# Keys scattered into the score stacks by transfers instead of transposes, and attention in pairs of heads with filler matmuls

## The chip, the cores and the metric

The kernel runs on the 8 cores of one Trainium2 chip. Each core computes 256 of the 2 x 1024 tokens, and no core waits for another. The time of a run is the device time of the slowest core, in microseconds (us). Times inside a trace count from the first instruction of core 3, the slowest core of the profiled execution.

## The reference

Four layers follow each other on x (2 x 1024 x 256), each with a conditioning vector of 64 values. Cut to what matters:

```
# layer 0: RMSNorm, gated GELU feed-forward with quantised activations, residual
# layer 1: adapter whose weights are generated from the conditioning vector, residual
# layer 2, attention (16 heads of 16 dimensions, 1024 keys):
n = gamma * rmsnorm(x) + beta
q, k, v = split(n @ W_q.T), split(n @ W_k.T), split(n @ W_v.T)
attn = softmax(0.25 * q @ k.T)
x = x + alpha * ((attn @ v) @ W_o.T)
# layer 2, feed-forward: x + alpha * (silu(n @ gate.T) * (n @ hidden.T)) @ out_w.T
# layer 3: layer norm with a conditioned shift
```

## The kernel before

The program is written by hand, one list of instructions for each engine, with semaphores between them; their order is the order in the code. A core holds all 1024 tokens of its batch row (its own 256 first), because it needs the keys and values of all of them. The tokens go through layers 0 and 1 in 8 tiles of 128, and from the adapter on in three parts (`SUBS`): part 0 has tiles 0 to 3, parts 1 and 2 have two tiles each.

float32 products that have to be exact are made of two halves, high and low, in the type float32r: `passes` issues high*high, low*high and high*low. So a projection of two tiles, or of 512 columns, is a run of 6 or 12 matmuls.

Attention needs the scores twice. The first time (queries on the output partitions, `units` of kind "M", L1184) only the maximum of each row is taken, by VectorE (L906). The negated maximum is then written into the query tile `QT` as one more dimension beside a row of ones in the keys, so that the second pass (keys on the partitions, L1342) gives scores minus maximum, and ScalarE takes their exponential out of PSUM (L659) into `PT`, which TensorE multiplies by the values (`weigh`, L1231). Both passes read stacks: `KS` and `QS` hold, for each of 8 pairs of heads, one head in partitions 0 to 63 and the other in partitions 64 to 127 (`SLOT`), in each slot the query or key in halves (high, low, high, and the row of maxima or ones).

Before, keys leave the projection with tokens on the partitions: ScalarE copies the high half (L524) and the values (L526), VectorE makes the low half (L798). `turn` then transposes them on TensorE (L1152), and ScalarE (L542), once VectorE (L805), copies 512 columns of the turned stack from PSUM to `KS` or `QS`. `TURNS` lists 20 turns, 16 of keys and 4 of queries.

A maximum unit before is one head and 512 scores of each query row (or two query tiles by 256). 24 of them are placed before the exponentials (`first`, `second`, `last` for pairs 0 and 1, `ahead` for pairs 2 and 3), the other 40 beside them, in the steps of 4 groups of two pairs. A "T" unit turns the queries again once the maxima of a pair are written, "O" and "W" turn the outputs, and the group's exponentials wait for its T. 64 exponentials of 512 columns run through 4 banks.

GpSimd splits weights into halves (L392, L393), computes reciprocal roots (L383, L384) and fills constants. SyncE issues every transfer.

## Time and profile before

| what | value |
|---|---|
| time, three executions | 232.29, 234.06 and 234.53 us, median 234.06 |
| span of the profiled execution, slowest core (3) | 231.8 us |
| spans of the 8 cores | 222.0 to 231.8 us |
| TensorE busy | 202.7 us, 87% of the span |
| VectorE, ScalarE, GpSimd busy | 142.6, 107.2 and 59.2 us |
| first score matmul of the second pass | 155.38 us |
| last `weigh` starts | 198.88 us |

The profiled execution has no time of its own on record, only its span; the median of the three timed executions lies 2.3 us above that span, and a time is made of a span by adding these 2.3 us. Busy times are those of one engine; what sets the time is the chain of waits, which changes engine from stage to stage.

### The profile page before, as it was taken

The numbers are of one execution on the slowest core, as the hardware profiler recorded it, in microseconds if no ns is written. First come the engines' busy times: TensorE is split into PE (matmuls) and PEld (weight loads), VectorE is DVE, ScalarE is ACT, GpSimd is POOL, SyncE is SP. The second block draws the span as 40 slices with busy tenths as digits, with TensorE's granted clock in tenths as the row PEclk, the third lists the DMA queues.
The fourth block names the chain that finished last, engine by engine and source line by source line (L and its number), as shares of the span: only waits on it lengthen the run. The fifth ranks groups of instructions, "written<-read, shape, count | busy, mean of one in ns | idle before, by whom it ended". The sixth has DMA issues, their size and how long they took to land.

```text
span 231.8 us, 3871 instructions; the slowest of 8 cores (222.0 to 231.8 us)
## 1 busy us (share of the span) xinstructions
PE 202.7 (87%) x1529; PEld 146.0 (63%) x1529; DVE 142.6 (62%) x265; ACT 107.2 (46%) x217; POOL 59.2 (26%) x60
## 2 busy tenths in 40 slices
PE   4953799999999996997599989999999997989990
PEld 3931677766665762785488657666565644559990
DVE  2622599276757571999746876778988821046554
ACT  2124622162221420356367656568868798622110
POOL 1002000022001301644250250029999500010003
PEclk9977599999999997999899997999999999999998
DMA  4999999999879996000000089100000000000001
GB/s 93 240 203 277 238 384 273 353 297 301 253 95 338 342 324 234 3 0 0 0 3 0 13 190 322 69 0 0 3 1 3 0 3 0 3 0 0 3 0 45
DMA packets 7937, 28.42 MB, mean 123 GB/s; under 512 B 1008, under 2 KB 2480, under 8 KB 5616
## 3 DMA queue, kind: packets, MB, share of 16 engines
q1 hardware_dynamic: 7920, 28.19, 41.9%
q8 instruction: 12, 0.20, 0.3%
q14 instruction: 5, 0.04, 0.1%
HBM read 27.92 MB, written 0.26 MB: 122 GB/s over the span
## 4 chain that ended last, share of the span: by engine, by line
PE 55%; DMA 16%; DVE 15%; ACT 7%; issue 3%; SPq 2%; POOL 1%; POOLq 0%; DVEq 0%; ACTq 0%
PE PS L1019 11%; DMA ring<-in_genT 9%; DMA RAW<-in_upT 8%; PE PS L980 7%; PE PS L1184 6%; PE PS L1231 6%; PE PS L1386 5%; PE PS L1152 4%; PE PS L1038 4%; DVE NM L906 3%; ACT PT L659 3%; PE PS L1342 3%; PE PS L1060 2%; DVE wuL L694 1%; ACT QTS L566 1%
## 5 line engine op out<-in xcount | busy, mean ns | idle before, releaser
L906 DVE TENSOR_REDUCE NM<-PS 128x1 f32<-128x512 f32 (+1 forms) x64 | 41.4, 685 | 10.7 <-PE PS L1184 10.6
L659 ACT ACTIVATE PT<-PS 128x512 f32<-128x512 f32 x64 | 33.9, 618 | 4.9 <-PE PS L1342 4.7
L1019 PE MATMUL PS<-upH,HH 128*128 128x512 f32 x64 | 23.3, 447 | 7.3 <-ACT upH L551 4.6
L1184 PE MATMUL PS<-KS,QS 64*128 64x256 f32 (+1 forms) x96 | 24.5, 374 | 1.4 <-DVE NM L906 0.9
L559 ACT ACTIVATE HID<-PS,st 128x512 f32<-128x512 f32 x16 | 10.9, 688 | 30.6 <-PE PS L1019 23.9
L383 POOL TENSOR_SCALAR st<-st 128x4 f32<-128x4 f32 (+2 forms) x8 | 1.5, 192 | 87.4 <-ACT junk L475 29.1
L813 DVE SCALAR_TENSOR_TENSOR HID<-PS,st,HID 128x512 f32<-128x512 f32 x16 | 11.9, 747 | 18.0 <-PE PS L1019 18.0
L1019 PE MATMUL PS<-upH,HL 128*128 128x512 f32 x64 | 21.0, 411 | 0.0
L1019 PE MATMUL PS<-upL,HH 128*128 128x512 f32 x64 | 20.9, 409 | 0.0
L1038 PE MATMUL PS<-ring,cond 128*32 128x256 f32 x256 | 17.6, 400 | 3.0 <-DMA ring<-in_genT 3.0
L1184 PEld LDWEIGHTS PS<-KS,QS 64*128 64x128 f32 x96 | 13.6, 192 | 9.8 <-issue 5.8
L1019 PEld LDWEIGHTS PS<-upH,HH 128*128 128x128 f32 x64 | 11.7, 204 | 12.8 <-ACT upH L551 6.1
L1231 PE MATMUL PS<-PT,VS 128*32 128x256 f32 x256 | 17.1, 385 | 1.5 <-ACT OTS L647 1.1
L1342 PE MATMUL PS<-QS,KS 64*128 64x256 f32 x128 | 17.1, 311 | 0.9 <-ACT PT L659 0.9
L1019 PEld LDWEIGHTS PS<-upH,HL 128*128 128x128 f32 x64 | 13.0, 203 | 3.2
L1342 PEld LDWEIGHTS PS<-QS,KS 64*128 64x128 f32 x128 | 11.9, 185 | 4.5 <-ACT PT L659 2.5
L1019 PEld LDWEIGHTS PS<-upL,HH 128*128 128x128 f32 x64 | 12.5, 197 | 3.4 <-DVE upL L723 0.4
L1038 PEld LDWEIGHTS PS<-ring,cond 128*32 128x32 f32 x256 | 7.1, 112 | 10.3 <-DMA ring<-in_genT 4.5
L566 ACT ACTIVATE QTS<-PS 128x1024 bf16<-128x1024 bf16 x8 | 8.2, 1024 | 11.1 <-PE PS L1050 11.1
L1231 PEld LDWEIGHTS PS<-PT,VS 128*32 128x32 f32 x256 | 6.8, 109 | 7.4 <-ACT PT L659 2.8
L542 ACT ACTIVATE KS<-PS 128x512 fp32r<-128x512 f32 x15 | 8.8, 597 | 5.3 <-PE PS L1152 5.1
L723 DVE TENSOR_TENSOR upL<-RAW,upH 128x1024 fp32r<-128x1024 f32 x4 | 4.9, 1224 | 10.2 <-ACT upH L551 10.2
(195 smaller groups left out, 417.8 us busy)
## 6 DMA issues: line engine op xcount, KB each, us to landing
ring<-in_genT SPq DMA_DIRECT2D x16, 1024.0 KB, 10.4
RAW<-in_upT SPq DMA_DIRECT2D x4, 512.0 KB, 12.3
ghRaw<-in_ghT SPq DMA_DIRECT2D x4, 512.0 KB, 10.1
XTR<-in_xT SPq DMA_DIRECT2D x2, 512.0 KB, 15.2
X<-in_x SPq DMA_DIRECT2D x2, 512.0 KB, 20.0
downRaw<-in_downT SPq DMA_DIRECT2D x1, 1024.0 KB, 21.3
ooRaw<-in_outT SPq DMA_DIRECT2D x1, 1024.0 KB, 13.4
qkvRaw<-in_qkvT SPq DMA_DIRECT2D x1, 768.0 KB, 11.0
```

Of the source, the lines that this page charges most:

```text
L559: nc.scalar.activation(HID[:, t % 2, half * W:(half + 1) * W], PS[:, (2 * u) % 3, :], ACT.Gelu, scale=rs0[:, t:t + 1]).then_inc(gelu_made, 1)
L566: nc.scalar.activation(QTS[:, v % 2, :, :].rearrange("p f n -> p (f n)"), PSB[:, 0:FF], ACT.Copy).then_inc(qt_read, 1)
L659: nc.scalar.activation(PT[:, e % PTS, :], PS[:, EXP_BANKS[e % 4], :], ACT.Exp, scale=0.25).then_inc(exp_made, 1)
L813: nc.vector.scalar_tensor_tensor(h, PS[:, (2 * u + 1) % 3, :], rs0[:, t:t + 1], h, ALU.mult, ALU.mult).then_inc(hid_made, 1)
L906: nc.vector.tensor_reduce(dst, src, AX.X, ALU.max, negate=True).then_inc(s1_read[bank], 1)
L980: mm = nc.tensor.matmul(dst, stationary[a], moving[b_], start=(first and n == 0), stop=(last and n == 2))
L1019: mm = nc.tensor.matmul(PS[:, n % 3, :], (HH, HL)[a][c][:, k, cols], (upH, upL)[b_][:, k, w:w + W], start=(a, b_, k) == (0, 0, 0), stop=(b ...
L1038: mm = nc.tensor.matmul(PS[32 * j:32 * j + 32, 4 + d // PIECES, 0:D], cond2[:, 32 * e:32 * e + 32], ring[:, d % RING, first:first + D], st ...
L1184: mm = nc.tensor.matmul(PS[:, bank, cols], QS[rows, p, P * a:P * a + P], KS[rows, p, keys], start=True, stop=True)
L1231: mm = nc.tensor.matmul(PS[32 * h:32 * h + 32, 7, 0:OWN], VS[:, kt, 4 * g + h, :], PT[:, (4 * J + h) % PTS, OWN * kk:OWN * kk + OWN], star ...
L1342: mm = nc.tensor.matmul(PS[:, EXP_BANKS[(e + j) % 4], OWN * kk:OWN * kk + OWN], KS[rows, p, P * kt:P * kt + P], QS[rows, p, :], start=True ...
L1386: mm = nc.tensor.matmul(PS[:, 5 + f % 3, OWN * vg:OWN * vg + OWN], (ghH, ghL)[a][:, k, ws], (A5H, A5L)[b_][:, k, :], start=(a, b_, k) == ( ...
```

## The change

The key projection is turned round: the weights are the stationary operand and the tokens stream, so that `PS` holds key dimensions on the partitions and 512 (part 0) or 256 tokens in the columns. GpSimd splits the key weights in an order of columns that puts dimension d of pair p on partition 8d + p. ScalarE copies the high half to `KH`, VectorE makes `KL`, and `scatter_keys` moves them into `KS` with one transfer for each of three rows of a slot (high, high, low): six transfers for each part of the tokens, three for the first heads of the pairs on SyncE's queue, three for the second heads in ScalarE's program, on its own queue. The row of ones is filled by GpSimd over all of `KS` before (`key_ones`). The 16 turns of keys, their 16 copies and the fills of `KT` are gone; 4 turns of queries are left.

Values come in four projections of two tiles (`PROJ`), and the order of projections is K, K, V, Q, V, K, V, K, V.

A maximum unit now is a pair of heads in two banks, and VectorE reduces 1024 columns at once: 32 units instead of 64. 20 of them come before the exponentials, since `AHEAD` is 6, and 12 beside them. Behind each of the last 16 of those 20, TensorE runs three matmuls of 512 columns whose result nobody reads (`fill`). An exponential is one pair and 1024 columns, 32 instead of 64, through two pairs of banks. T turns the queries of two pairs. GpSimd no longer waits for the turns before it splits `ghRaw`.

```diff
-PTS = 8
+PTS = 4
...
+PROJ = (("K", 0, 0, 0), ("K", 0, 1, 1), ("V", 0, 0, 5), ("Q", 0, 0, 7), ("V", 0, 2, 5),
+        ("K", 1, 0, 7), ("V", 1, 4, 5), ("K", 2, 0, 4), ("V", 2, 6, 6))
...
+TURNS = ((0, 0, 0), (2, 1, 1), (4, 0, 0), (6, 1, 1))
...
-EXP_BANKS = (4, 5, 6, 3)
+EXP_BANKS = (3, 5)
+PLACES = (2, 0)
...
-AHEAD = 2
-BESIDE = 8 * EARLY + 4 * AHEAD + EARLY
+AHEAD = 6
+BESIDE = 4 * EARLY + 2 * AHEAD + 1
...
+    return [("M", p, q, c) for c in chunks for q in ((0, 1) if SUBS[c][1] == 4 else (-1,))]
...
+    turn = [("T", g, 0, 0) for g in range(GRP)]
+    steps = [[m[2][:1], m[2][1:], [], m[3][:1], [], m[3][1:], [], turn[1:2] + m[4][:1]],
+             [[], m[4][1:] + [("O", 0, 0, 0)], [], m[5][:1], [], m[5][1:], [], turn[2:3] + m[6][:1]],
+             [[], m[6][1:] + [("O", 1, 0, 0)], [], m[7][:1], [], m[7][1:], [], turn[3:]],
+             [[], [("W", 0, 0, 0)], [], [("O", 2, 0, 0)], [], [], [], []]]
+    return first, second, last, ahead, turn[:1], steps
...
+        def scatter_keys(engine, u, j, part):
+
+            first, n = SUBS[u]
+            tokens = slice(P * first, P * (first + n))
+            for r in ((0, 1), (2,))[part]:
+                engine.dma_start(KS[SLOT * j + r:SLOT * j + SLOT:4, :, tokens].bitcast(F32),
+                                 (KH, KL)[part][:, j, tokens].bitcast(F32)).then_inc(k_in[u], 16)
...
+            sp.wait_ge(ks_ones, RING)
+            for u in range(NS):
+                sp.wait_ge(high_made, KEYS_MADE[u])
+                scatter_keys(sp, u, 0, 0)
+                sp.wait_ge(low_made, KEYS_MADE[u])
+                scatter_keys(sp, u, 0, 1)
...
+            def key_ones(s):
+                gp.wait_ge(gen_mm, 2 * PIECES - RING + s + 1)
+                nc.gpsimd.memset(KS[:, 2 * s:2 * s + 2, :].bitcast(F32), 1.0).then_inc(ks_ones, 1)
+
+            for s in range(RING - 1):
+                key_ones(s)
+            for k in range(KD):
+                hi, lo = (w[:, k, 0:D].rearrange("c (j d p) -> c j d p", j=2, d=DH) for w in (qkvH, qkvL))
+                halves(hi, lo, qkvRaw[:, k, 0:D].rearrange("c (p j d) -> c j d p", j=2, d=DH))
+            halves(qkvH[:, :, D:], qkvL[:, :, D:], qkvRaw[:, :, D:]).then_inc(qkvw_ready, 1)
+            key_ones(RING - 1)
...
-            gp.wait_ge(turn_mm, len(TURNS))
...
+            def scatter(u, part):
+                act.wait_ge((high_made, low_made)[part], KEYS_MADE[u])
+                scatter_keys(act, u, 1, part)
+
             projected(0)
+            projected(1)
+            act.wait_ge(ks_ones, RING)
+            scatter(0, 0)
             x1_high(3)
-            query_high()
+            projected(2)
+            scatter(0, 1)
+            projected(3)
             affine(1)
             relu(2)
-            projected(2)
-            projected(3)
-            squares2(2)
             projected(4)
             projected(5)
+            scatter(1, 0)
+            squares2(2)
+            scatter(1, 1)
             turned(0)
-            affine(2)
             projected(6)
             turned(2)
+            affine(2)
             projected(7)
-            turned(3)
-            turned(4)
+            scatter(2, 0)
             projected(8)
-            for n in range(5, 8):
-                turned(n)
+            scatter(2, 1)
...
+                    bank = EXP_BANKS[e % 2]
+                    nc.scalar.activation(PT[:, e % PTS, :], PS[:, bank:bank + 2, :].rearrange("p b n -> p (b n)"),
+                                         ACT.Exp, scale=0.25).then_inc(exp_made, 1)
...
+                            src = PS[:, bank:bank + 2, :].rearrange("p j (q n) -> p j q n", q=OT)
...
+            def fill(count, bank):
+                for _ in range(count):
+                    nc.tensor.matmul(PS[:, bank, :], qkvH[:, 1, 0:P], qkvH[:, 0, 0:W], start=True, stop=True)
...
             project(0)
+            project(1)
             turn_x1(3)
-            project(Q_UNIT)
+            project(2)
+            project(3)
             turn_normed(1)
             adapter_down(2)
-            project(2)
-            project(3)
+            project(4)
             adapter_up(2)
-            project(4)
             project(5)
             turn(0)
             turn(1)
-            turn_normed(2)
             project(6)
             turn(2)
-            turned_stacks(1)
+            turn(3)
+            turn_normed(2)
+            turned_stacks(len(TURNS) - 1)
+            pe.wait_ge(k_in[0], 96)
             units(first_units[:2])
             project(7)
-            units(first_units[2:4])
-            turn(3)
-            turn(4)
             project(8)
...
+            units(first_units[2:])
+            pe.wait_ge(low_made, 4)
+            for n, u in enumerate(ahead_units + second_units + last_units):
+                if n == len(ahead_units):
+                    pe.wait_ge(k_in[1], 96)
+                if n == len(ahead_units + second_units):
+                    pe.wait_ge(k_in[2], 96)
+                units([u])
+                fill(3, 7)
             units(before)
+            pe.wait_ge(low_made, 5)
+            pe.wait_ge(v_made, 4)
             for g in range(GRP):
+                for s in range(8):
+                    e = 8 * g + s
+                    I, p = s // 2, 2 * g + s % 2
+                    if s == 0:
+                        t = turned_at["T", g]
+                        pe.wait_ge(s1_read[unit_place(t)], place_uses(t))
+                    if e >= 2:
+                        pe.wait_ge(exp_made, e - 1)
+                    for kk in range(2):
+                        kt = 2 * I + kk
+                        for j in range(2):
+                            rows = slice(SLOT * j, SLOT * j + SLOT)
+                            mm = nc.tensor.matmul(PS[:, EXP_BANKS[e % 2] + j, OWN * kk:OWN * kk + OWN],
+                                                  KS[rows, p, P * kt:P * kt + P], QS[rows, p, :],
+                                                  start=True, stop=True)
+                            if kk == 1:
+                                mm.then_inc(s2_mm, 1)
+                    if s % 2 and 4 * g + I >= 1:
                         weigh(4 * g + I - 1)
                     units(steps[g][s])
```

The order of instructions, on TensorE from the adapter of the last part to the first maxima. `AH_119` is part 0's input, `AH_120` and `AH_121` those of parts 1 and 2, `XN_115` the normed tokens of part 2, QT and KT the query and key tiles. Before:

```order
L1152 MATMUL PS<-identF,QT 128x128 x4
L1152 MATMUL PS<-identF,KT 128x128 x4
L1107 MATMUL PS<-identF,XN_115 128x128 x4
...
L1152 MATMUL PS<-identF,KT 128x128 x4
L1184 MATMUL PS<-KS,QS 128x512 x2
...
L1184 MATMUL PS<-KS,QS 128x512 x2
L1152 MATMUL PS<-identF,KT 128x128 x8
```

Now:

```order
L1183 MATMUL PS<-identF,QT 128x128 x8
...
L1183 MATMUL PS<-identF,QT 128x128 x8
L1135 MATMUL PS<-identF,XN_115 128x128 x4
L1222 MATMUL PS<-KS,QS 128x512 x4
L1008 MATMUL PS<-AH_121,qkvH 128x256
...
L1008 MATMUL PS<-qkvH,AL_124 128x256
L1222 MATMUL PS<-KS,QS 128x512 x6
L1190 MATMUL PS<-qkvH 128x512 x3
L1222 MATMUL PS<-KS,QS 128x512 x2
```

The first maxima stood between key turns and projections; now all four query turns and the turn of part 2's normed tokens stand ahead of them, two units stand alone, and the rest follow behind both projections of part 2, each with its fillers.

ScalarE from the first projection on, before (R is the adapter's activation, A the affine input of part 1):

```order
L524 ACTIVATE KT<-PS 128x16x32
L526 ACTIVATE VS<-PS 128x16x16
L483 ACTIVATE T1H_100<-PS 128x512
L533 ACTIVATE QT<-PS 128x32x16 x2
L510 ACTIVATE A_117<-PS,VEC 128x256 x2
L494 ACTIVATE R_106<-PS,bdv 128x256
L524 ACTIVATE KT<-PS 128x16x32
L526 ACTIVATE VS<-PS 128x16x16
L524 ACTIVATE KT<-PS 128x16x32
L526 ACTIVATE VS<-PS 128x16x16
L502 ACTIVATE junk,st<-X 128x256 x2
```

Now:

```order
L557 ACTIVATE KH<-PS 128x512 x2
L333 DMA KS<-KH 16x8x512 x2
L521 ACTIVATE T1H_100<-PS 128x512
L560 ACTIVATE VS<-PS 128x32x16
L333 DMA KS<-KL 16x8x512
L566 ACTIVATE QT<-PS 128x512 x2
L548 ACTIVATE A_117<-PS,VEC 128x256 x2
L532 ACTIVATE R_106<-PS,bdv 128x256
L560 ACTIVATE VS<-PS 128x32x16
L557 ACTIVATE KH<-PS 128x2x256
L333 DMA KS<-KH 16x8x256 x2
L540 ACTIVATE junk,st<-X 128x256 x2
```

The second key projection, three transfers and the first values now stand ahead of the query copies, and the next key copy and two transfers ahead of the squares of part 2 (junk).

VectorE ahead of the exponentials, before and now, from the split of part 2's input (the low halves of the last tiles apart):

```order
L906 TENSOR_REDUCE NM_63<-PS 128x1 [waits s1_mm] x3
L906 TENSOR_REDUCE NM_63<-PS 128x2 [waits s1_mm] x6
L881 TENSOR_REDUCE QT<-NM_63 128x2x2 [waits s1_read2]
L906 TENSOR_REDUCE NM_63<-PS 128x2 [waits s1_mm] x2
L881 TENSOR_REDUCE QT<-NM_63 128x2x2 [waits s1_read2]
```

Now:

```order
L939 TENSOR_REDUCE NM_63<-PS 128x2 [waits s1_mm] x14
L939 TENSOR_REDUCE NM_63<-PS 128x2x2 [waits s1_mm] x3
L914 TENSOR_REDUCE QT<-NM_63 128x2x2 [waits s1_read0]
L939 TENSOR_REDUCE NM_63<-PS 128x2x2 [waits s1_mm]
L914 TENSOR_REDUCE QT<-NM_63 128x2x2 [waits s1_read1]
```

The two writes of negated maxima (L881, now L914), for which the first T waits, stood behind 16 reductions of 512 columns; now they stand behind all 20 of 1024 columns.

## Rows read from the trace of the kernel before

**Rows 1.** The page, busy time: us, share of the span, instructions.

```profile
PE 202.7 (87%) x1529; PEld 146.0 (63%) x1529; DVE 142.6 (62%) x265; ACT 107.2 (46%) x217; POOL 59.2 (26%) x60
```

**Rows 2.** Two stretches: length, busy us and instructions by engine, clock, DMA share, GB/s.

```profile
117.00:155.40 38.40, 36.97 (x204) 27.05 (x204) 26.53 (x52) 24.45 (x52) 8.82 (x13) 0.96 0.31 90
155.40:200.00 44.60, 41.57 (x469) 24.99 (x467) 28.46 (x54) 37.42 (x76) 26.86 (x17) 1.00 0.01 2
```

**Rows 3.** The chain of waits, 116 to 200 us: start, duration, what.

```profile
116.93 1.50 PE PS L980 x6
118.86 1.45 PE PS L980 x12
...
129.39 0.66 PE PS L1107 x4
...
131.87 0.43 PE PS L1184 x2
...
150.43 0.59 PE PS L1152 x4
...
155.38 0.59 PE PS L1342 x7
...
169.21 0.37 PE PS L1190 x2
...
198.88 1.07 PE PS L1231 x16
```

**Rows 4.** Instructions by line and form, 116 to 156 us: busy us, mean ns | idle.

```profile
L1152 PE MATMUL PS<-identF,KT 128*128 128x128 f32 x64 | 10.9, 303 | 0.0
L906 DVE TENSOR_REDUCE NM<-PS 128x1 f32<-128x512 f32 x16 | 10.7, 688 | 4.9 <-PE PS L1184 4.9
L542 ACT ACTIVATE KS<-PS 128x512 fp32r<-128x512 f32 x15 | 8.8, 597 | 5.3 <-PE PS L1152 5.1
```

**Rows 5.** ScalarE in order of time: start, us.

```profile
120.33 1.09 ACT L533 ACTIVATE QT<-PS 128x512 fp32r<-128x512 f32 x2 [0.51 <-PE PS L980]
121.31 1.03 ACT L510 ACTIVATE A<-PS,VEC 128x256 f32<-128x256 f32 x2
122.21 0.49 ACT L494 ACTIVATE R<-PS,bdv 128x256 f32<-128x256 f32 x1
...
125.88 0.42 ACT L502 ACTIVATE junk<-X 128x256 f32<-128x256 f32 x1 [0.63 <-DVE X L771]
...
155.66 4.03 ACT L659 ACTIVATE PT<-PS 128x512 f32<-128x512 f32 x8
```

**Rows 6.** SyncE's issues (start, us), and a transfer's time to landing from the page.

```profile
46.72 0.89 SPq L328 DMA_DIRECT2D biasU<-in_bduT  x1
131.47 0.33 SPq L357 DMA_DIRECT2D woRaw<-in_woT  x1
```

```profile
woRaw<-in_woT SPq DMA_DIRECT2D x1, 256.0 KB, 3.4
```

**Rows 7.** VectorE in order of time: start, us.

```profile
107.62 1.22 DVE L820 TENSOR_REDUCE st<-HID 128x1 f32<-128x1024 f32 x1
...
155.53 3.25 DVE L906 TENSOR_REDUCE NM<-PS 128x1 f32<-128x512 f32 x5 [0.32 <-PE PS L1184]
```

**Rows 8.** Line L1342 in 196.90 to 196.96 us: durations, first and last start.

```profile
L1342 PE MATMUL PS<-QS,KS x2: 381/382/382, 196.9 to 196.9; 64*128 64x256 f32 x2
```

**Rows 9.** The page: a ScalarE copy of 1024 columns, busy and mean ns.

```profile
L566 ACT ACTIVATE QTS<-PS 128x1024 bf16<-128x1024 bf16 x8 | 8.2, 1024 | 11.1 <-PE PS L1050 11.1
```

**Rows 10.** VectorE and GpSimd around 93 us, in order of time.

```profile
93.42 3.70 DVE L694 TENSOR_TENSOR wuL<-wu,wuH 128x256 fp32r<-128x256 f32 x1
```

```profile
93.32 3.52 POOL L393 TENSOR_TENSOR qkvL<-qkvRaw,qkvH 128x1536 fp32r<-128x1536 f32 x1
101.39 0.19 POOL L383 TENSOR_SCALAR st<-st 128x4 f32<-128x4 f32 x1 [4.55 <-ACT junk L502]
...
102.64 2.34 POOL L422 MEMSET VS<- 128x2048 f32 x1
```

More of the change, by code:

```diff
@@ L107, in attention_plan, with unit_kinds, unit_place, unit_bank @@
     m = {p: maxima(p, (1, 2) if p < EARLY + AHEAD else (0, 1, 2)) for p in range(EARLY, PAIRS)}
[L109 to L130 removed]
+    turn = [("T", g, 0, 0) for g in range(GRP)]
[4 more added lines that the diff above has]
+    return first, second, last, ahead, turn[:1], steps
+def unit_kinds():
+    first, second, last, ahead, before, steps = attention_plan()
+    return [u[0] for u in first + ahead + second + last + before + [u for g in steps for s in g for u in s]] + ["O", "W"]
+KINDS = unit_kinds()
+def unit_place(n):
+    if n < BESIDE:
+        return n % 2
+    return int(KINDS[n] == "M")
+def unit_bank(n):
+    return PLACES[unit_place(n)]
+def unit_signals(n):
+    return sum(2 if KINDS[m] == "M" else 1 for m in range(n + 1))
+def place_uses(n):
+    return sum(unit_place(m) == unit_place(n) for m in range(n + 1))
 def build(nc, xT, x, condT, smallW, upT, downT, genT, bddT, wdT, wuT, bduT, bd, bu,
@@ L1367, in _ @@
             pe.wait_ge(xb5_made, 1)
-            for n in range(unit[0] - 3, unit[0]):
-                pe.wait_ge(s1_read[unit_bank(n)], bank_uses(n))
+            pe.wait_ge(s1_read[0], place_uses(unit[0] - 1))
             for i in range(OT):
```

365 lines of the change are left out of this document (142 added, 223 removed), and 4 rows, old and new, of the table TURNS.

## The prediction

> **What bounds the kernel now.** I read the page first. TensorE is busy 87% of the span and every other engine at most 62% [rows 1], but that busy time holds the pipelined tail of each matmul, so it doesn't say that matmuls alone set the time. I then cut the span where the change begins and where the exponentials begin and end [rows 2]. The reader is to see that both stretches touched by the change, 38.4 and 44.6 us, have a full-looking TensorE, a VectorE at 26.5 and 28.5 us, and a ScalarE that rises from 24 to 37 us. The chain of waits gives the dates [rows 3]: projection from 116.9 us, first maxima at 131.9, first scores of the second pass at 155.4, last product with the values at 198.9. In between, the key turns stand on the chain again and again, each 0.59 for four transposes. So the first stretch is bound by TensorE's list, in which turns and maxima alternate, and VectorE waits 4.9 us there for score matmuls [rows 4]. The second is a coupling of TensorE and ScalarE with neither full. Outside these two stretches the change touches only GpSimd's fills and splits.
>
> **What is removed.** 64 transposes of keys, 10.9 us of modelled busy time [rows 4]; by the chain it is 16 x 0.59 = 9.4 us of TensorE's list. 15 of the 16 copies of turned keys on ScalarE lie in rows 4, 8.8 us busy. The question is what is late once they are gone.
>
> **The projections, in order of time.** A run of 6 matmuls by 512 takes 1.50, one of 12 by 256 takes 1.45 [rows 3]; the columns are the same in sum before and after, so the projections cost nothing new, only their order does. Before, the query projection was second and its copies began at 120.3, the affine of part 1 at 121.3, the adapter activation at 122.2 [rows 5]. Now K, K and V stand before Q: Q ends two runs later, at 120.3 + 2 x 1.4 = 123.1. ScalarE's query copies take 1.09, the affine 1.03, the activation 0.49 [rows 5]: 125.6, which is 3 us later than before. The three transfers that ScalarE issues ahead of that fall between 120.5 and 123, where it waits for TensorE anyway; they cost nothing up to about 0.5 us each. VectorE then makes the low half of the activation (until 126.3) and the input halves of part 1 (127.6), TensorE runs the key projection of part 1 (1.45, until 129.2), ScalarE copies its high half (129.8), issues two transfers and only then does the squares of part 2. What an issue costs on ScalarE no row shows. SyncE's are 0.33 for 256 KB and 0.89 for 128 KB behind others [rows 6]; the lower end is 0, if the issue is handed off at once, the upper 0.89. I take 0.45, near the free-standing one. Squares at 130.8, then, against 125.9 before [rows 5].
>
> From the squares to the turn of part 2's normed tokens it took 125.9 to 129.4, 3.5 us, before [rows 3, 5]: 134.3 now. After that turn (0.45) TensorE waits for the fourth query stack, whose copy on VectorE stands behind the normed tokens: 135.3 for the first maximum unit, against 131.9. That is a new wait of 3.4 us, with 133.5 to 137.5 as bounds (issues at 0 or 0.89 in the three that lie on this path, the fourth stack hidden or not).
>
> **The landing of the keys** isn't that wait by my sum. 256 KB landed 3.4 us after issue when alone [rows 6]; six of them are issued from 120.5 to 123, and even if they share one transfer's rate, 6 x 3.4 = 20 us from 120.5 is the upper bound (141), while overlapping fully they land by 127. I take 130, since transfers in the trace overlap (0.31 DMA share with 90 GB/s in that stretch, rows 2). The Trainium skill, page DMA: Bandwidth & Descriptors, section Issuing engines are not separate DMA queues, says that transfers issued by ScalarE and SyncE run on the same 16 engines and interleave, so that a second issuer saves only sequencer time; by that the second queue takes three issues off SyncE and moves them to ScalarE, and the sum stays as it is. No row here has a transfer of ScalarE.
>
> **Maxima before the exponentials.** The first reduction starts at 135.8 and ends at 137.0. VectorE splits part 2's input (until 138.4), does unit two (139.5), and then waits, since both projections of part 2 stand ahead of unit three on TensorE: 138.4 + 2 x 1.45 + 0.5 = 141.8. From there it has 18 units without a pause. Five reductions of 512 columns take 3.25, so one each (3.25 - 0.69)/4 = 0.64; one of 1024 took 1.22 alone [rows 7]. I take 1.16 in a row (0.64 is about 0.11 fixed and 0.53 for 512 columns), with 1.07 and 1.28 as ends. 18 x 1.16 = 20.9: 162.7. Two writes of maxima, the T of four transposes (0.59), its copy on ScalarE (0.6) and latencies: first scores of the second pass at 164.4, against 155.4: **+9.0 us**. Of the 20 units only 8 belong to pairs 0 and 1, which the exponentials wait for; 12 are work that could be done beside them, and this is where most of the 9 us lies.
>
> **The fillers** cost nothing as long as VectorE covers them: three at 1.5/6 = 0.25 each are 0.75, and a unit's matmuls are one pass of 512 columns for both heads, since two heads in different rows of the array start together [rows 8], 0.25. That makes 1.0 against 1.16. If that cover goes (two heads one after the other, 1.25), the stretch grows by 16 x 0.1 = 1.4 us. The clock was 0.96 there and 1.00 in the next stretch [rows 2], so the fillers have little to give back: at most 4% of the stretch, off the path if VectorE bounds it.
>
> **The exponentials.** Eight of 512 columns take 4.03, so 0.49 each in a row [rows 5]; a copy of 1024 takes 1.02 alone [rows 9], hence 0.95 in a row with latency, 1.9 for two. TensorE does for two: two score groups at 0.43, one `weigh` at 1.0, the next scores only after that, so ScalarE waits as long as the extra units of the odd steps take. These are 11 maximum units at 0.3, three T at 0.59, three O and one W at 0.37 [rows 3]: 6.6 us. An O waits for ScalarE's copy of the outputs, which now stands behind one exponential more, 0.7 twice. With the start (0.5) and the last `weigh` (1.0): 16 x 1.9 + 6.6 + 1.4 + 1.5 = 39.9 us, against 44.6 now [rows 2]: **-4.7 us**. The ends: all extra units hidden gives 33.3 (-11), none of the coupling gone 43 (-1.6). The nearer row is the 37.4 us of ScalarE busy now, which the wider exponentials lower by 64 x 0.49 - 32 x 0.95 = 1 us; that speaks against the lower end.
>
> **GpSimd.** Four fills of 2048 columns at 2.34 [rows 10] are 9.4 us, three of them while it waits for weights. The split of the attention weights becomes six instructions, and the fourth fill follows; the whole ends by 100, before the 4.55 us of idle that end at 101.4 [rows 10] are used up: 0. VectorE's low half of `wu` took 3.70 beside GpSimd's split of 3.52 [rows 10] and began right behind it. The Trainium skill, page SBUF — State Buffer, section SBUF: two separate sides, says that an operation of VectorE with two SBUF inputs and a GpSimd operation lock each other out for a whole instruction; the trace agrees (they end within 0.3 us of each other). With shorter pieces VectorE may get in up to 3 us sooner, but its next step needs ScalarE's activation and meets the 1024-column piece: between -1.6 and +0.6, I take 0. That GpSimd no longer waits for the turns is worth nothing, as its splits are done long before the feed-forward.
>
> **Sum**: 231.8 + 9.0 - 4.7 = 236.1 us of span, plus 2.3 between span and median: **238.4 us**, 1.9% slower.
>
> **Rivals.** (A) *The exponentials give it all back.* If TensorE's extra units hide fully, the second stretch runs at ScalarE's rate, 34 to 36 us, and with +9.0 the result is 232.5 to 235: no change that counts. For it speaks that neither engine is full now; against it, that each odd step puts a unit between `weigh` and the next scores. Chance 0.2. (B) *VectorE never pauses*: faster. Its work from 117 us to the exponentials is 20 x 1.16 and 11 us of smaller steps, 34 us, so with no more than 4 us of idle time the second pass starts at 156.5, and 231.8 + 1.1 - 4.7 + 2.3 = 230.5. It decides when less than about 5 us of my 12 us of idle remains, that is when the first unit starts by 130 and no gap stands behind the second. Against it are the query copies at 123. Chance 0.08. (C) *Transfers set the start.* The keys land late (rate of one transfer, 141) or an issue holds ScalarE for about a microsecond; the first unit comes 3 to 6 us later still: 241 to 244. Chance 0.14. (D) *The turns weren't the bound and go without effect, with the rest cancelling*, that is within A's range by other means: 0.03. The forecast itself: 0.55.
>
> **How the numbers follow.** 1% is about what a measurement of this kernel can tell from no change, 231.7 to 236.4. The forecast's own spread (first unit -2 to +2, reduction rate -1.6 to +2.2, exponentials -2 to +3) puts about a fifth of it below 236.4. Same: 0.2 x 0.9 from A, D, 0.09 from the forecast's low side, less what of A lies above the bound: 0.26. Faster 0.08. Slower 0.66. The range 234.0 to 242.5 leaves out B, the low end of A and the far end of C.
>
> **What would show it.** First maximum unit near 135.3 on core 3 (moved by the start of the projection); VectorE without idle from the third unit to the T, at about 1.16 a reduction; second pass at 47.5 to 48 us after the first projection where it was 38.8; last `weigh` 38 to 40 us after that; exponentials near 1.02 each with waits in odd steps only. The forecast is wrong if keys land after 134, if VectorE's reductions are much off 1.16, if the first unit starts before 132, or if the exponentials take under 37 us.

## The result, and the profile after

| kernel | median, us (range) | ratio to before, 95% interval |
|---|---|---|
| before, same chip | 234.3 (232.3 to 234.7) | 1 |
| changed | 247.2 (246.6 to 248.4) | 1.059 [1.053, 1.065] |

The change makes the kernel 5.9% slower. I had forecast 238.4 us and a range up to 242.5; the direction was right, the size was not. Some executions fall in a slower state, mostly with one die at a lower granted clock; the ratios, and the medians in the table below, leave them out. The profiled execution's slowest core is core 4, span 244.8 us; its first projection starts at 115.7 (116.6 on core 3 of before, just ahead of the first piece of [rows 3]).

The page, busy time (rows 1 of before):

```profile
PE 206.7 (84%) x1549; PEld 148.5 (61%) x1549; DVE 141.4 (58%) x230; ACT 94.0 (38%) x156; POOL 66.7 (27%) x64
```

ScalarE lost 13 us of work and VectorE 1 us; TensorE gained 4 and GpSimd 7.5. The windows of core 4 (length; busy us and instructions of TensorE, its weight loads, VectorE, ScalarE, GpSimd; clock; DMA share; GB/s) are cut at the first projection, the first maximum unit, the first scores of the second pass and the start of the last matmul of the last `weigh`; compare rows 2, whose second stretch ends 0.4 us further on:

```profile
115.70:138.30 22.60, 17.29 (x116) 15.38 (x114) 10.24 (x19) 9.32 (x20) 4.41 (x7) 0.88 0.40 106
138.30:171.80 33.50, 28.55 (x126) 16.87 (x127) 26.29 (x27) 4.71 (x8) 19.61 (x13) 0.90 0.41 126
171.80:212.60 40.80, 35.34 (x452) 20.64 (x452) 17.44 (x25) 34.48 (x40) 10.62 (x8) 1.00 0.01 2
```

These three stretches are the measure for all that follows. I call them **start** (first projection to first maximum unit), **maxima** (to the first scores of the second pass) and **exponentials** (to the start of the last matmul of the last product with the values). What lies behind them is 32.2 to 32.3 us in the median of every run. Each number is the median of the eight cores of one profiled execution, worked out from the starts of the matmuls; that is less noisy than a total, but it holds what the granted clock did on those cores.

| kernel | start | maxima | exponentials | sum | time, median (executions) | before beside it |
|---|---|---|---|---|---|---|
| before | 15.7 | 22.3 | 44.5 | 82.9 | 234.3 (4) | |
| changed | 21.5 | 34.0 | 42.1 | 97.6 | 247.2 (4) | 234.3 |
| e1 no fillers | 21.9 | 31.4 | 42.8 | 96.5 | 246.2 (4) | 234.7 |
| e2 SyncE issues all | 19.6 | 33.4 | 43.0 | 96.1 | 245.2 (2) | 234.7 |
| e3 adjacent slots | 20.4 | 33.6 | 41.5 | 96.6 | 247.4 (1) | 234.7 |
| e4 two pairs ahead | 21.6 | 23.3 | 53.6 | 98.4 | 247.8 (4) | 234.7 |
| e5 before, paired exponentials | 15.7 | 22.3 | 45.8 | 84.6 | 234.4 (7) | 233.0 |
| e6 halves first | 21.7 | 32.2 | 42.6 | 95.6 | 244.0 (2) | 233.0 |
| e7 start undone, adjacent slots | 20.5 | 29.5 | 42.9 | 92.9 | 242.7 (4) | 233.0 |
| e8 two ahead, single heads beside | 21.5 | 23.7 | 48.1 | 93.3 | 242.6 (3) | 233.0 |
| e9 start undone, spread slots | 19.3 | 32.4 | 42.9 | 94.5 | 245.7 (3) | 233.9 |
| e10 e9 and e8 together | 18.7 | 19.6 | 45.6 | 86.0 | 237.6 (3) | 233.9 |
| e11 one filler | 21.4 | 36.1 | 43.1 | 100.5 | 250.5 (3) | 233.9 |
| e12 e10, turn hidden | 17.2 | 17.8 | 45.1 | 81.1 | 230.4 (4) | 232.8 |

(Medians are taken column by column, so a row's parts need not add up to its sum exactly. The kernel before took 232.8 to 234.7 us beside the experiments, so a time of one row is compared with that of another by its ratio to the kernel before.)

So the change cost 5.8 us in the start and 11.7 in the maxima, and brought 2.4 in the exponentials. The clock hides part of the last: six cores of the changed kernel had 0.96 in that stretch and took 42.1 us, as core 1 here, and two had 1.00 and took 40.8, against 44.5 on the seven cores of before that had 1.00. At the same clock the exponentials brought 3.7.

```profile
169.17:211.30 42.13, 36.82 (x451) 21.49 (x452) 17.44 (x25) 34.47 (x40) 11.36 (x9) 0.96 0.01 2
```

ScalarE in order of time, changed kernel (rows 5 of before):

```profile
122.90 2.06 ACT L566 ACTIVATE QT<-PS 128x512 fp32r<-128x512 f32 x2 [0.25 <-PE PS L1008]
...
130.61 1.45 ACTq L333 DMA_DIRECT2D KS<-KH  x2
132.16 0.42 ACT L540 ACTIVATE junk<-X 128x256 f32<-128x256 f32 x1 [1.58 <-issue]
```

The two query copies take 2.06 instead of 1.09, and the squares of part 2 stand 1.58 us behind two issues. The chain of waits there:

```profile
134.17 1.43 DVE XN L816 x2
135.60 0.61 DVE QS L839
136.21 0.14 issue
136.35 1.08 PE PS L1183 x4
137.43 0.85 PE PS L1135 x4
...
138.29 0.79 PE PS L1222 x2
...
141.70 4.54 PE PS L1008 x24
146.25 0.47 PE PS L1222 x2
...
152.18 0.43 PE PS L1222 x2
152.61 0.91 PE PS L1190 x3
153.52 0.43 PE PS L1222 x2
...
170.30 0.64 PE PS L1233 x4
...
170.97 0.61 ACT QS L679
...
171.71 0.50 PE PS L1369 x4
```

VectorE copies a query stack (`QS`) only after the normed tokens (`XN`), and TensorE's last turn (1.08, half clock) stands behind that. The two projections of part 2 take 4.54 us for 24 matmuls, where 12 took 1.45 in [rows 3]: the first 15 start 0.21 us apart, which is half clock, and the rest 0.12. Then 16 units follow, each with its fillers, one every 1.34 us: 0.43 for the pair, 0.91 for three fillers. VectorE's 18 reductions in that stretch have a mean of 1223 ns and wait for TensorE between them.

### The profile page after: what moved, and what is told of

Read it like the earlier page. It is cut to its first block, busy times and chain, and to the rows that moved or that the text cites. A ratio compares the mean times of both kernels' runs of the same rounds, so it can differ in the third digit from the quotient of the medians.

```text
span 244.8 us, 3817 instructions; the slowest of 8 cores (238.8 to 244.8 us)
## 1 busy us (share of the span) xinstructions
PE 206.7 (84%) x1549; PEld 148.5 (61%) x1549; DVE 141.4 (58%) x230; ACT 94.0 (38%) x156; POOL 66.7 (27%) x64
## 4 chain that ended last, share of the span: by engine, by line
PE 58%; DVE 13%; ACT 11%; DMA 9%; issue 3%; SPq 2%; POOL 1%; ACTq 1%; POOLq 0%; DVEq 0%
PE PS L1047 15%; PE PS L1008 10%; DMA RAW<-in_upT 6%; ACT PT L695 6%; PE PS L1190 5%; PE PS L1410 5%; PE PS L1066 5%; PE PS L1222 4%; DVE NM L939 4%; DMA ring<-in_genT 3%; PE PS L1088 3%; PE PS L1369 2%; PE PS L1274 2%; DVE XN L816 2%; PE PS L1078 1%
## 5 line engine op out<-in xcount | busy, mean ns | idle before, releaser
L939 DVE TENSOR_REDUCE NM<-PS 128x2 f32<-128x1024 f32 (+1 forms) x32 | 38.9, 1223 | 17.6 <-PE PS L1222 16.2
L695 ACT ACTIVATE PT<-PS 128x1024 f32<-128x1024 f32 x32 | 31.0, 1025 | 6.3 <-PE PS L1369 6.2
L1047 PE MATMUL PS<-upH,HL 128*128 128x512 f32 x64 | 21.9, 426 | 0.0
L1066 PE MATMUL PS<-ring,cond 128*32 128x256 f32 x256 | 17.1, 398 | 1.0 <-DMA ring<-in_genT 1.0
L1222 PE MATMUL PS<-KS,QS 64*128 64x256 f32 (+1 forms) x96 | 15.9, 389 | 2.3 <-DVE NM L939 2.3
L1190 PE MATMUL PS<-qkvH 128*128 128x512 f32 x48 | 15.6, 433 | 0.0
L1222 PEld LDWEIGHTS PS<-KS,QS 64*128 64x128 f32 x96 | 7.9, 189 | 12.6 <-issue 10.4
L1369 PE MATMUL PS<-QS,KS 64*128 64x256 f32 x128 | 12.9, 301 | 2.6 <-ACT QS L679 2.0
L597 ACT ACTIVATE QTS<-PS 128x1024 bf16<-128x1024 bf16 x8 | 8.2, 1023 | 11.7 <-PE PS L1078 11.7
L1369 PEld LDWEIGHTS PS<-QS,KS 64*128 64x128 f32 x128 | 9.1, 185 | 5.8 <-ACT PT L695 2.3
L1088 PE MATMUL PS<-dwn,QTS 128*128 128x256 bf16 x64 | 11.0, 329 | 0.2
## 6 DMA issues: line engine op xcount, KB each, us to landing
X<-in_x SPq DMA_DIRECT2D x2, 512.0 KB, 19.3
```

The source lines that it names most:

```text
L695: nc.scalar.activation(PT[:, e % PTS, :], PS[:, bank:bank + 2, :].rearrange("p b n -> p (b n)"), ACT.Exp, scale=0.25).then_inc(exp_made, 1)
L939: nc.vector.tensor_reduce(dst, src, AX.X, ALU.max, negate=True).then_inc(s1_read[place], 1)
L1047: mm = nc.tensor.matmul(PS[:, n % 3, :], (HH, HL)[a][c][:, k, cols], (upH, upL)[b_][:, k, w:w + W], start=(a, b_, k) == (0, 0, 0), stop=(b ...
L1066: mm = nc.tensor.matmul(PS[32 * j:32 * j + 32, 4 + d // PIECES, 0:D], cond2[:, 32 * e:32 * e + 32], ring[:, d % RING, first:first + D], st ...
L1088: mm = nc.tensor.matmul(PS[:, 7, D * (t % 2):D * (t % 2) + D], QTS[:, t % 2, f, :], dwn[:, f, :], start=(f == 0), stop=(f == FT - 1))
L1190: nc.tensor.matmul(PS[:, bank, :], qkvH[:, 1, 0:P], qkvH[:, 0, 0:W], start=True, stop=True)
```

## The experiments

None leaves out a part of the computation.

**e1, no fillers.** 

```diff
                 units([u])
-                fill(3, 7)
```

> The changed kernel without the three filler matmuls behind each of the 18 maximum units. Theory (TensorE sets the pace of these units, 1.34 us each, because three fillers and the change of weights between the head pair and the filler cost it 0.9 us): the period falls to the 1.22 us that one reduction takes on VectorE plus at most 0.05, so 18 x 0.1 = 2 us come off and the time is 244.5 to 246 us against 247.2. Rival (the fillers hold the clock up, and without them the granted clock goes to 0.5 for the rest of the attention): T, its copy and the first scores run at half clock and every first step of a group is longer; 1 to 4 us slower than the changed kernel.

Measured: 246.2 us, ratio 1.053 [1.043, 1.064], just above the theory's range. The maxima shrink by 2.6 us, but mean clock falls from 0.96 to 0.90 and the exponentials grow by 0.7. Both theories had a part; the sum falls by 1.1, so the gain on TensorE's pace is larger than the loss by clock. Core 4, maxima and the chain inside it:

```profile
133.80:165.20 31.40, 19.17 (x79) 11.07 (x78) 25.09 (x27) 4.72 (x8) 16.58 (x12) 0.61 0.47 134
```

```profile
145.74 15.85 DVE NM L939 x14
```

Here VectorE is the bound without a gap, 15.85/14 = 1.13 us a reduction, even at a clock of 0.61.

**e11, one filler** (`fill(1, 7)`).

> The changed kernel with one filler instead of three behind each maximum unit ahead of the exponentials. Theory (the 0.9 us of three fillers is what makes TensorE slower than VectorE there; one filler is 0.24 us plus a change of weights): first unit to second pass 31.4 to 32 us as without fillers (34.0 with three), and if one filler is enough to keep the clock, the rest stays at 42.1 and the time is 244.8 to 245.5. Rival (one filler gives neither: clock 0.90 as without fillers): last weigh 42.8 us behind the second pass and the time 246 or more.

Measured: 250.5 us, ratio 1.069 [1.059, 1.080], and a sum of 100.5 us against 96.5 with none and 97.6 with three: slower than both. My theory failed on seven of eight cores (maxima 35.2 to 36.2) and held on one (31.0), which kept its clock. First core 5, then core 4, each the maxima stretch:

```profile
130.30:161.20 30.90, 21.98 (x94) 12.09 (x94) 25.09 (x27) 4.67 (x8) 17.59 (x12) 0.89 0.41 136
```

```profile
137.10:173.40 36.30, 31.05 (x94) 16.60 (x94) 26.31 (x27) 4.71 (x8) 21.99 (x14) 0.55 0.35 116
```

At half clock a unit and its one filler take 0.72 each on TensorE (core 4):

```profile
150.15 0.80 PE PS L1222 x2
150.95 0.72 PE PS L1190
151.67 0.72 PE PS L1222 x2
```

1.44 a period, above VectorE's 1.13; at full clock the filler hides (30.9 us). So no filler gives 31.4 us on core 4 at a clock of 0.61, one gives 36.3 at 0.55, and three give 33.5 at 0.90. Here a filler cost nothing only while TensorE's unit plus fillers stayed under VectorE's 1.13, at the clock that was in fact granted.

**e2, all transfers issued by SyncE.**

```diff
+                scatter_keys(sp, u, 1, 0)
...
+                scatter_keys(sp, u, 1, 1)
...
-                act.wait_ge((high_made, low_made)[part], KEYS_MADE[u])
-                scatter_keys(act, u, 1, part)
```

> All key transfers are issued by SyncE; ScalarE issues none. Theory (the nine issues stand in front of ScalarE's own work, 0.54 to 0.87 us each, and hold up the squares of part 2, from which the chain to the first maximum unit runs): the squares of part 2 start 1.4 to 3 us earlier, the first unit 1.5 to 2.5 us earlier, time 244.5 to 246 us. Rival (the landing of the keys sets the first unit, or SyncE's queue, which now has all 18 transfers, makes them land later): first unit at the same offset of 22.6 us from the first projection or later, time 247 to 250.

Measured: 245.2 us (two executions), ratio 1.048 [1.032, 1.064]. First unit 1.9 us earlier and the time as the theory said; 256 KB of high parts still land in 4.1 us. The sum falls by 1.5 only, since the exponentials are 0.9 longer in the median: five of the cores have a clock of 0.92 there.

**e3, adjacent slots.** One dimension's four entries no longer stand beside each other; a rank has 16 adjacent rows, as before.

```diff
-    rearrange("p q h (d r) -> p q h d r", r=4)
+    rearrange("p q h (r d) -> p q h d r", r=4)
-    KS[SLOT * j + r:SLOT * j + SLOT:4, :, tokens]
+    KS[SLOT * j + DH * r:SLOT * j + DH * r + DH, :, tokens]
```

> The four entries of a dimension no longer stand beside each other in the query and key layout: each rank has 16 adjacent entries, as in the kernel before, so the query copies write runs and a key transfer writes 16 adjacent partitions instead of every fourth. Theory (the write at every fourth element is what makes ScalarE's copies 1.03 us each instead of 0.55 and VectorE's low part 1.07 instead of 0.69): both fall back, ScalarE and VectorE are each free 1.0 and 0.4 us sooner, and the time falls by 0 to 1.4 us (245.8 to 247.2). Rival (the spread over partitions is what lets a transfer land quickly): landings of the 256 KB pieces rise from 4.2 to 6.4 us to over 8, the units of the second part wait for them, and the time is over 248.

Measured: 247.4 us (one execution), ratio 1.062 [1.043, 1.080]. ScalarE's two query copies are back at 1.09 and VectorE's low part, 1.07 in the changed kernel, at 0.69 (core 1):

```profile
124.36 1.09 ACT L566 ACTIVATE QT<-PS 128x512 fp32r<-128x512 f32 x2
...
125.48 0.69 DVE L829 TENSOR_TENSOR QT<-PS,QT 128x512 fp32r<-128x512 f32 x1 [0.78 <-ACT QT L566]
```

But the landings nearly double. SyncE's transfers on core 3, of the changed kernel and then of this one (size, median us to landing):

```profile
KS<-KH SPq DMA_DIRECT2D x2, 256.0 KB, 4.8
KS<-KL SPq DMA_DIRECT2D x1, 256.0 KB, 6.5
```

```profile
KS<-KH SPq DMA_DIRECT2D x2, 256.0 KB, 8.3
KS<-KL SPq DMA_DIRECT2D x1, 256.0 KB, 12.4
```

The start gained 1.0 us all the same: on no core did the first unit wait for the landing. The rival was right about landings, wrong about their effect here.
**e6, halves of part 2 first.**

```diff
-            units(first_units[:1])
             input_halves(2)
-            units(first_units[1:2])
+            units(first_units[:2])
```

> The changed kernel with the input halves of part 2 ahead of the first maximum reduction on VectorE, where the kernel before has them, instead of behind it. Theory (the two projections of part 2 wait for these halves, 2.2 us of TensorE idle, and run at half clock behind that): they start 1.2 us earlier, the third unit comes 1 to 1.5 us earlier and with it the second pass; first unit to second pass 32.5 us instead of 34, time 246 to 246.5. Rival (VectorE only swaps the order: the second and third reductions come later by what the halves take): first unit to second pass at 34, time 247.

Measured: 244.0 us (two executions), ratio 1.047 [1.037, 1.056]; maxima 32.2 against 34.0, where the theory had 32.5. The place is the theory's. The time is 2 us below its range, of which 1.3 us is the chip's: the kernel before took 233.0 us there instead of 234.3.

**e7 and e9, the start undone as a whole.** e7 is e1 + e2 + e3 + e6 and the query projection ahead of the value projections; e9 is the same with the spread slots and the three fillers kept.

```diff
-PROJ = (("K", 0, 0, 0), ("K", 0, 1, 1), ("V", 0, 0, 5), ("Q", 0, 0, 7), ...
+PROJ = (("K", 0, 0, 0), ("K", 0, 1, 1), ("Q", 0, 0, 7), ("V", 0, 0, 5), ...
```

> The changed kernel with everything undone at once that was found late ahead of the exponentials and is not the number of units: no fillers, all key transfers issued by SyncE, the four entries of a dimension in runs of 16 again, the query projection ahead of the two value projections, the input halves of part 2 ahead of the first reduction. Theory (these add up, being in a row): first unit at 18.0 to 19.0 us from the first projection instead of 21.5, first unit to second pass 30 to 31 us instead of 34, time 241.5 to 243.5. Rival (they lie beside each other, since the first unit waits for the last of several chains that end close together): first unit at 19.5 or later, time 244.5 to 246.

> As the run with the whole start undone, but with the key layout of the changed kernel (every fourth partition) and with the fillers: all transfers issued by SyncE, the query projection ahead of the two value projections, the halves of part 2 ahead of the first reduction. Theory (in that run the first unit waited for the keys' landing, 12 us for the low parts of part 0 in runs of 16 partitions, and not for the chains I had shortened; with the spread layout they land in 4 to 5.6 us): first unit at 17.8 to 18.6 us from the first projection instead of 20.5 there and 21.5 in the changed kernel, first unit to second pass 32 us, time 241.5 to 243.5. Rival (the query projection does not matter, the first unit follows from the normalised input of part 2 alone): first unit at 19.3 us or later as with SyncE's issues alone, time 244 or more.

Measured: e7 242.7 us, 1.042 [1.035, 1.049]; e9 245.7 us, 1.049 [1.040, 1.058]. In e7 the time is as expected and the maxima 0.5 us better, the start is not (20.5, as its rival had it): the low keys' landing is now what the first unit waits for, as on core 3.

```profile
122.50 0.22 SPq L333
...
122.76 12.61 DMA KS<-KL
...
135.50 1.22 PE PS L1221 x4
```

With spread slots this wait is gone and the start is 19.3, 18.7 on three of the cores; I had said 17.8 to 18.6, and 241.5 to 243.5 us for the time. Start and time are those of e9's rival. My theory was right about what e7 waited for and too high on what the query's place is worth: 0.3 us in the median against e2, 0.9 on the best cores, not 1.45. What still held the first unit was the copy behind the normed tokens: with that copy moved ahead the start is 17.2 (e12).

**e4, two pairs ahead instead of six.** 

```diff
-AHEAD = 6
+AHEAD = 2
```

and the eight units spread one to a step beside the exponentials.

> Only two head pairs' first-chunk maxima ahead of the exponentials instead of six: 8 of the 20 units move from before the first exponential to beside the exponentials, one to a step. Theory (what is done before the first exponential is the dearest place for a maximum, 1.34 us each of the path): the second pass starts 8 x 1.34 = 10.7 us earlier, and of that 2 to 7 us are given back, since an exponential step (0.97 us) is shorter than a reduction with its turn-around on one place (about 1.8 us); time 238.5 to 243.5. Rival (it is all given back because units on a single place now set the pace, 20 x 1.8 = 36 us plus the turns of the groups): last weigh 50 us or more behind the start of the second pass, time 247 or more.

Measured: 247.8 us, ratio 1.059 [1.048, 1.070]. The maxima shrink by 10.7 us, as both said, and the exponentials grow by 11.5: the rival. Its chain on core 0:

```profile
180.02 1.24 DVE NM L939
181.29 0.55 PE PS L1222 x4
181.87 1.24 DVE NM L939
```

Reduction, matmuls, reduction: 1.85 us a unit. All of these units share one place of two banks, as the exponentials hold four, and TensorE writes it only after VectorE has read it.

**e8, the same with units of one head on three banks in rotation.** `AHEAD` is 2 as in e4. In the new kind of unit each head has its own matmul, bank and reduction, and the units are spread evenly over the first 22 steps.

```diff
-    return int(KINDS[n] == "M")
+    return (1, 2, 0)[(n - BESIDE) % 3]
```

> Two head pairs' first-chunk maxima ahead of the exponentials, as in the run with two ahead, but the maxima beside the exponentials are of one head (one bank) each, on three banks in rotation, instead of two heads on one place of two banks. Theory (the single place is what gave the 10.7 us back: TensorE writes it only after VectorE has read it, 1.8 us a unit): the stretch from the second pass to the last weigh falls from 53.6 to 41 to 44 us, the second pass stays at 45 us from the first projection, time 235 to 238.5. Rival (the exponential stretch is held by VectorE's and TensorE's work as a whole, not by the places): 50 us or more, time 244 or more.

Measured: 242.6 us, ratio 1.039 [1.032, 1.047]. The exponentials fall from 53.6 to 48.1; both are between theory and rival. By core the exponentials are 45.0 on three, at a clock of 1.00, and 47.6 to 50.6 on five, at 0.93 to 0.86; e10 shows where that clock is lost.

**e10, e9's start and e8's units.**

> The start of the run before this one together with two pairs ahead and maxima of one head on three banks beside the exponentials. Theory (the pieces add up): first unit at 18.2, second pass at 40 to 41 us from the first projection, last weigh 45 to 48.5 us behind that, time 236 to 239; the changed kernel's loss is then accounted for to within 4 us of the kernel before. Rival (the loss has another source, such as half clock at the second pass, that grows when the start is shortened): stretch from the second pass to the last weigh 50 us or more, time 241 or more.

Measured: 237.6 us, ratio 1.017 [1.008, 1.026], inside the theory's range. Of the 14.7 us by which the changed kernel's sum stands above before, these edits take away 11.6. The exponentials stretch on core 1 and on core 4:

```profile
148.80:193.80 45.00, 40.72 (x468) 24.25 (x467) 27.77 (x53) 35.17 (x40) 22.29 (x14) 1.00 0.02 8
```

```profile
151.40:201.90 50.50, 46.61 (x468) 27.28 (x468) 27.76 (x53) 35.18 (x40) 23.42 (x15) 0.86 0.06 23
```

Same instructions, clock 1.00 against 0.86, 5.5 us. TensorE is busy 41 of 45 us, and what its clock takes from it goes straight into the time: it is the bound here. A `weigh` near the start of the stretch took 1.86 at half clock on core 4, and 1.00 on core 1:

```profile
155.23 1.86 PE PS L1295 x16
```

**e5, paired exponentials alone, in the kernel before.**

```diff
-                    nc.scalar.activation(PT[:, e % PTS, :], PS[:, EXP_BANKS[e % 4], :], ACT.Exp, scale=0.25).then_inc(exp_made, 1)
+                    if s % 2 == 0:
...
+                        nc.scalar.activation(PT[:, slot:slot + 2, :].rearrange("p b n -> p (b n)"),
+                                             PS[:, bank:bank + 2, :].rearrange("p b n -> p (b n)"),
+                                             ACT.Exp, scale=0.25).then_inc(exp_made, 2)
```

> The kernel before with one part of the change alone: an exponential covers the two heads of a pair (1024 columns, 32 instead of 64 of them); keys, maxima, turns and their order stay as before. Theory (the exponentials' gain is real but smaller than ScalarE's saving, because VectorE's maxima beside them have three banks of their own here): ScalarE needs 31 us instead of 38.5, the stretch from the first second-pass scores to the last weigh falls from 44.5 to 39.5 to 42 us, time 230 to 232.5 against 234.8. Rival (pairs make the scores, exponentials and weighs wait for each other, so that the halves of two banks no longer overlap): the stretch stays at 44 to 46 and the time within 1% of before.

The order of the four banks changes with it, so that the two of a pair lie side by side. Measured: 234.4 us, ratio 1.005 [1.000, 1.009]: the rival. First ScalarE's exponentials before (core 3), then here (core 3):

```profile
L659 ACT ACTIVATE PT<-PS 128x512 f32<-128x512 f32 x64 | 33.9, 618 | 4.9 <-PE PS L1342 4.7
```

```profile
L661 ACT ACTIVATE PT<-PS 128x1024 f32<-128x1024 f32 x32 | 31.5, 1029 | 8.4 <-PE PS L1346 8.1
```

2.4 us less work came back as 3.4 us more waiting for scores, and the stretch grew by 1.3 us, at a clock of 1.00 on six cores. So less work of ScalarE bought nothing. Whether it never was the bound, or the pairs made scores, exponentials and products wait for each other, as the rival had it, this run alone does not part; that TensorE was busy 41.57 of the 44.60 us before speaks for the first.

**e12, e10 with two moves.** VectorE copies the second query turn ahead of the normed tokens, and the first turned stack comes one unit before the last of those ahead. With the second move go one more filler ahead of the second pass and the exchange of the exponentials' two pairs of banks.

```diff
-            normed(2)
             turned(1)
+            normed(2)
...
-            units(before)
+            units(before + ahead_units[3:])
+            fill(1, 7)
```

> The run before with two more moves: VectorE copies the second query turn ahead of the normalised input of part 2 (it stood behind it and TensorE's next turn waited for its bank), and the first turned stack comes one unit before the last of the units ahead, so that its copy is hidden. Theory (both stand on the path with their own length: 1.8 us between the copies and the first unit, 1.5 us for the turn, its copy and the waits round them): first unit at 16.9 to 17.6 us from the first projection, second pass at 35 to 36.5, last weigh 45 to 46 behind that, the sum to the last weigh 80.5 to 82.5 against 82.9 in the kernel before and 86.0 in the run before this one, time 232.5 to 235. Rival (TensorE's half clock at the start of the second pass, seen on two of eight cores in the run before, 50.5 instead of 45 us, now hits more cores since the pass starts earlier): time 237 or more.

Measured: 230.4 us, ratio **0.990 [0.987, 0.993]**: 1.0% faster than the kernel before. Start 17.2, second pass at 36.0, exponentials 45.1, sum 81.1, all inside the expectation; the time is 2.1 us below it. Core 6, the slowest, whose maxima are 1.5 us above the median of the cores, the three stretches:

```profile
113.10:130.30 17.20, 15.65 (x116) 14.10 (x114) 9.95 (x19) 9.91 (x23) 4.42 (x7) 1.00 0.54 125
130.30:149.60 19.30, 16.68 (x84) 11.04 (x84) 15.51 (x19) 4.59 (x8) 3.67 (x4) 0.91 0.56 134
149.60:194.70 45.10, 40.91 (x469) 24.46 (x468) 28.55 (x54) 35.12 (x40) 26.61 (x17) 1.00 0.13 43
```

The exponentials are at 45.1 on all eight cores; the half clock that two cores of e10 had there is gone. I did not run the turn's move, the copy's move and the filler apart, so how much of that is owed to which stays open.

## Why the prediction was wrong, step by step

I compare on the profiled cores, each date from its own first projection (116.6 before, 115.7 after).

**Start of the first unit**: forecast 18.7 us (135.3), measured 22.6; core 4 has the latest of all cores, the median is 21.5. The squares of part 2 were forecast at 14.2 and came at 16.5. The terms that failed: the two issues on ScalarE in front of the squares, taken at 0.45 each, are 0.54 and 0.87, and moving all issues away gave 1.9 us (e2); the query copies, taken at 1.09 from [rows 5], are 2.06 with a write at every fourth element, and the adjacent layout gave 1.0 (e3). A third had no term: the two key projections with which the stretch starts took 3.57 us on core 4, the first matmuls at half clock, and 2.75 on core 4 of e2. From the squares to the turn of the normed tokens I carried over 3.5 us; it is now 5.3 (132.16 to 137.43), because the copy of a query stack stands behind the normed tokens on VectorE and TensorE's turn of the next stack waits for its bank. I had named that wait, but behind the turn of the normed tokens instead of ahead of it, and put 0.5 on it. Half clock made it longer: the two turns take 1.08 and 0.85 here, and on core 4 of e2:

```profile
130.47 0.63 PE PS L1183 x4
131.10 0.44 PE PS L1135 x4
```

On the landing of the keys I was right: it was not the wait. Once the start is shorter, it needs the spread slots to stay so (e7).

**From there to the third unit**: forecast 6.5, measured 8.0 (138.29 to 146.25). The order of input halves and projections was as I put it, but I took the projections at 2 x 1.45. TensorE had idled in the waits before (2.0 us ahead of its last query turn, 2.2 ahead of these projections), its granted clock was half, and they took 4.54. No term of mine had the clock here. e6 shows that the order of the halves is worth 1.8 by itself.

**Eighteen units at 1.16**: from the third unit to the second pass forecast 22.6, measured 25.5. The reduction was right, 1.13 back to back (e1). The step that failed is "the fillers cost nothing". Passes of 512 columns at 0.25 gave 0.75 for three fillers and 0.25 for the pair, 1.0; measured are 0.91 and 0.43, 1.34, behind 16 of the 18 units, and 16 x 0.18 = 2.9 us is the miss. By the starts of the single matmuls the third filler comes 0.24 behind the second, as I took it, but the first 0.42 behind the pair, the second 0.34 behind the first and the next pair 0.33 behind the third. So the missing 0.34 lies around the changes between a head pair on 64 rows and a filler on 128; what makes them cost that is not shown, as I did not run them by themselves. Without fillers 2.6 us come back.

**The 12 units beside pairs 0 and 1** I named as the place where most of the loss lies. Eight of them are 10.7 us of it (e4). What the prediction did not say is that they can't simply be moved: on one double place beside the exponentials a unit costs 1.85 (e4), and only single heads on three banks take them (e8, e10).

**The exponentials**: forecast -4.7 us, measured -3.4 to the end of the last `weigh` (41.2 against 44.6), and -2.4 in the median of the cores (-3.7 between cores at a clock of 1.00). The step read [rows 2] as "a coupling of TensorE and ScalarE with neither full"; but 41.57 of 44.60 us were TensorE's. Pairing alone gave nothing (e5). The gain went with the eight units of two heads that left the stretch, where TensorE is busy 35.3: with as many maxima beside the exponentials as before it takes 45.1, paired exponentials and all (e12), against 44.5.

These four misses are 3.9 + 1.5 + 2.9 + 1.3 = 9.6 us; the first projection came 0.9 earlier than before, which leaves 8.7, the difference between 236.1 and 244.8 of span. **The range** failed because the first unit lay 1.7 us past its upper bound (137.5), the pace of 1.34 past its own (1.28), and the half clock in the projections had none.

**Rivals.** A did not come: the exponentials gave 2.4 of 17.5 back. B failed at its own condition, a first unit by 130. C was half right: the issues on ScalarE, not the landing; its 241 to 244 was nearer than my number. **GpSimd** at zero held: the first projection starts at 112.8 us in the median of the cores, 113.5 before. What the removed turns were worth, 9.4 us of TensorE's list in the prediction, no run shows by itself: with the same number of maxima ahead of the second pass, the maxima stretch takes 19.6 us in e10 and 17.8 in e12 against 22.3 before, while the start is 3.0 and 1.5 us longer.

## What to carry to other kernels

When an engine is busy for nearly all of a stretch (TensorE here, 41.57 of 44.60 us), try it as the bound first, whatever waits the chain of that stretch names, and ask of each saving whether it takes work off that engine. Work done ahead of a stage cost its full length here (1.34 us a unit), and work beside the stage cost by the buffers that it had there (1.85 us a unit on one place); a move needs both the time and the banks. Filler matmuls have to fit under the engine that they hide behind at the clock that is granted, with what the changes between them and the work around them take: one filler was worse than none and worse than three.

## What the hardware showed that I had not expected

- With one filler, TensorE's clock decided between two outcomes: 0.55 on core 4 and 36.3 us for the maxima, 0.89 on core 5 and 30.9 us, with the same instructions (e11). In e9 the maxima took 30.3 us on two cores at 1.00 and 32.4 on cores at 0.91. In the exponentials 0.86 against 1.00 cost 5.5 us (e10).
- A transfer between two places of SBUF into every fourth partition landed in about half the time of one into 16 adjacent partitions: 4.1 against 7.1 us for the high parts of 256 KB in e2 and e7, 6.5 against 12.4 for a low part in the changed kernel and e3.
- A float32 write with a step of four elements nearly doubled a ScalarE copy (0.55 to 1.03 us for 512 columns) and took VectorE's subtraction from 0.69 to 1.07.
- Two DMA issues in a row kept ScalarE idle for 1.38 and 1.58 us (core 4 of the changed kernel). The single issues of low parts, 0.87 and 0.54 us long, began during one of its instructions, and no idle time followed them.
